# Turned heads and turned row maxima move to the three PSUM banks that ScalarE reads, and GpSimd divides by the softmax sums

## The edit

The transposes of the heads and of the maxima now take a place in the ring of three banks that ScalarE empties, and stand after the multiplication by the values instead of before it. ScalarE copies the turned heads with their sums, undivided, to `heads` (nine columns for each head), and negates the turned maxima. GpSimd raises all 64 sums of a group of four token tiles to the power -1 and multiplies (128x64 and 128x512 elements, 24 times) before the output projection's transpose, which reads its result. VectorE's two routines, `dve_heads` and `dve_turn`, are gone.

```diff
 def taken_places():            # the ring of three banks; the same entries leave reduced_places()
+    put("turn", 0, 0)
     for step in range(LAST_STEP):
             for e in range(4 * t, 4 * t + 4):
                 put("exp", u, e)
+            if t == LAG + 1:
+                put("turn", u, 1)
+            if t == LAG + KT + 1 and u + 1 < UNITS:
+                put("turn", u + 1, 0)
+        if step % KT == 2 and KT < step <= STEPS + 2:
+            put("heads", *divmod(step // KT - 1, 2))
...
-    heads = k.sb("heads_tokens", [P, 2, KT, C])
+    heads = k.sb("heads_tokens", [P, 2, KT, H, VC])
+    heads_recip, heads_norm = k.sb("heads_recip", [P, 4, H]), k.sb("heads_norm", [P, 4, C])
+    minus_one = k.sb("minus_one", [P, 4, H])
...
     def pool_parts(pool, u, half):
-        pool.wait_ge(drained, reduced["turn", u, half] + 1)
+        pool.wait_ge(taken, seat["turn", u, half] + 1)
...
+    def pool_heads(pool, n, b, h):
+        at, group = output_index[n, b, h], slice(h * 4, h * 4 + 4)
+        sums = heads[:, b % 2, group, :, :]
+        pool.wait_ge(taken, seat["heads", (n * B + b) * QUADS + QUADS - 1, h] + 1)
+        if at:
+            pool.wait_ge(taken, seat[("o_turn", *OUTPUTS[at - 1])] + 1)
+        link(pool, pool.tensor_tensor(heads_recip[:, :, :], sums[:, :, :, D], minus_one[:, :, :], op=ALU.pow))
+        pool.tensor_tensor(heads_norm[:, :, :].rearrange("p t (h d) -> p t h d", d=D), sums[:, :, :, 0:D],
+                           heads_recip[:, :, :].unsqueeze(3).to_broadcast([P, 4, H, D]),
+                           op=ALU.mult).then_inc(heads_normed, 1)
...
     def pool_between(pool, step):
             since = step - output_step(n, b, h)
+            if since == -6:
+                pool_heads(pool, n, b, h)
...
     def pe_turn(pe, u, half):
-        slot_free(pe, at)
+        bank = open_bank(pe, "turn", u, half)
         pe.wait_ge(row_maxed, u * 2 + half + 1)
-        pe.transpose(slots[at % 2][0:16, 0, 0:P], row_max[:, :], k.ident[:, :]).then_inc(filled, 1)
+        pe.transpose(bank[0:16, 0:P], row_max[:, :], k.ident[:, :]).then_inc(scored, 1)
...
+    def pe_heads(pe, hh):
+        bank = open_bank(pe, "heads", *divmod(hh, 2))
         pe.wait_ge(heads_sb, hh + 1)
         for t in range(4):
+            last = pe.transpose(bank[:, t * P:(t + 1) * P], heads_t[:, t * P:(t + 1) * P], k.ident[:, :])
+        last.then_inc(scored, 1)
...
     def pe_step(pe, u, t):
-        pe_turned(pe, u, t)
         if u or t:
             pe_pv(pe, u * UNIT_STEPS + t - 1)
+        if t == LAG + 1:
+            pe_turn(pe, u, 1)
+        if t == LAG + KT + 1 and u + 1 < UNITS:
+            pe_turn(pe, u + 1, 0)
...
     def pe_output_turn(pe, n, b, h):
-        pe.wait_ge(drained, reduced["heads", (n * B + b) * QUADS + QUADS - 1, h] + 1)
+        pe.wait_ge(heads_normed, output_index[n, b, h] + 1)
         for t in range(4):
-            last = pe.transpose(bank[:, t * P:(t + 1) * P], heads[:, b % 2, h * 4 + t, :], k.ident[:, :])
+            last = pe.transpose(bank[:, t * P:(t + 1) * P], heads_norm[:, t, :], k.ident[:, :])
...
+    def act_turned_heads(act, hh):
+        u, half = divmod(hh, 2)
+        block, quad = u // QUADS, u % QUADS
+        bank = take(act, "heads", u, half)
+        if block >= 2:
+            act.wait_ge(heads_normed, (block - 2) * 2 + half + 1)
+        act.activation(heads[:, block % 2, half * 4:half * 4 + 4, quad * 4:quad * 4 + 4, :],
+                       bank[:, :].rearrange("p (t j d) -> p t j d", t=4, d=32)[:, :, :, 0:VC],
+                       ACT.Copy).then_inc(taken, 1)
+
+    def act_turned_max(act, u, half):
+        bank = take(act, "turn", u, half)
+        if u * 2 + half:
+            act.wait_ge(max_parts, u * 2 + half)
+        act.activation(neg[:, :], bank[0:16, 0:P], ACT.Copy, scale=-1.0).then_inc(taken, 1)
```

More of the change, by code:

```diff
@@ L316, in reduced_places @@
         put("max", 0, m)
-        if m == MAX_PAIRS // 2 + 1:
-            put("turn", 0, 0)
     for u in range(UNITS):
@@ L324, in reduced_places @@
                     put("max", u + ahead, (t - LAG) % UNIT_STEPS * 2 + i)
[L325 to L333, removed]
     return place
@@ L388, in stages @@
     max_chain, scored, taken, pv = k.sem("max_chain"), k.sem("scored"), k.sem("taken"), k.sem("pv")
-    heads_sb, recips = k.sem("heads_sb"), k.sem("recips")
+    heads_sb, heads_normed = k.sem("heads_sb"), k.sem("heads_normed")
     weights_in, chain = k.sem("weights_in"), k.sem("pool_chain")
@@ L407, in stages @@
     neg_parts = k.sb("neg_parts", [16, 3, P], BF16)
-    recips_sb = [k.sb(f"recip{p}", [P, 4, 4]) for p in range(2)]
     ident_b = k.sb("ident_b", [P, P], BF16)
@@ L856, in pe_turn @@
     def pe_turn(pe, u, half):
-        at = reduced["turn", u, half]
-        slot_free(pe, at)
+        bank = open_bank(pe, "turn", u, half)
         pe.wait_ge(row_maxed, u * 2 + half + 1)
-        pe.transpose(slots[at % 2][0:16, 0, 0:P], row_max[:, :], k.ident[:, :]).then_inc(filled, 1)
[L863 to L867, removed]
+        pe.transpose(bank[0:16, 0:P], row_max[:, :], k.ident[:, :]).then_inc(scored, 1)
+    def pe_heads(pe, hh):
+        bank = open_bank(pe, "heads", *divmod(hh, 2))
         pe.wait_ge(heads_sb, hh + 1)
         for t in range(4):
[L870 to L882, removed]
+            last = pe.transpose(bank[:, t * P:(t + 1) * P], heads_t[:, t * P:(t + 1) * P], k.ident[:, :])
+        last.then_inc(scored, 1)
     def near_columns(u, t):
@@ L1105, in act_heads @@
         if hh:
-            act.wait_ge(filled, reduced["heads", (hh - 1) // 2, (hh - 1) % 2] + 1)
+            act.wait_ge(scored, seat[("heads", *divmod(hh - 1, 2))] + 1)
         act.activation(heads_t[:, :], heads_bank[:, :], ACT.Copy).then_inc(heads_sb, 1)
+    def act_turned_heads(act, hh):
[12 more added lines that the diff above has]
+        act.activation(neg[:, :], bank[0:16, 0:P], ACT.Copy, scale=-1.0).then_inc(taken, 1)
     def act_project_turn(act, n, b, h):
@@ L1238, in dve_row_max @@
                           maxes[u % 2][:, half, :, :, 1], op=ALU.max).then_inc(row_maxed, 1)
[L1240 to L1261, removed]
     def dve_step(dve, u, t):
@@ L1274, in dve_step @@
             dve_row_max(dve, u + 1, 0)
[L1275 to L1282, removed]
     def dve_stats(dve, n, b, h):
@@ L1446, in _ @@
             pool.memset(ones[:, :], 1.0).then_inc(ident_ready, 1)
+            link(pool, pool.memset(minus_one[:, :, :], -1.0))
             pool.wait_ge(weights_in, 14 * 16)
@@ L1470, in _ @@
                 act_project_v(act, *key)
+            act_turned_max(act, 0, 0)
             for step in range(LAST_STEP):
@@ L1477, in _ @@
                         act_exp(act, u, e)
+                    if t == LAG + 1:
+                        act_turned_max(act, u, 1)
+                    if t == LAG + KT + 1 and u + 1 < UNITS:
+                        act_turned_max(act, u + 1, 0)
+                if step % KT == 2 and KT < step <= STEPS + 2:
+                    act_turned_heads(act, step // KT - 1)
                 act_between(act, step)
@@ L1497, in _ @@
                     pe_pv(pe, STEPS - 1)
-                if step == STEPS + 2:
-                    pe_heads(pe, UNITS - 1, 1)
+                if step % KT == 2 and KT < step <= STEPS + 2:
+                    pe_heads(pe, step // KT - 1)
                 pe_between(pe, step)
@@ L1509, in _ @@
                     dve_row_max(dve, 0, 0)
-                    dve_turn(dve, 0, 0)
             for step in range(LAST_STEP):
@@ L1517, in _ @@
                         dve_route(dve, step, i)
-                if step == STEPS + 2:
-                    dve_heads(dve, UNITS - 1, 1)
                 dve_between(dve, step)
```

## What the kernel has to compute

```python
# stages 0 and 2 (on x normed twice), B=4, N=1024, H=16, D=8
attn = softmax(q @ k.T / sqrt(D))             # stage 1 adds compute_bias(N, N, table)
y = (attn @ v).transpose(0, 2, 1, 3).reshape(b, n, d) @ w_proj
x = x + y
# stages 0 and 2 only
x = x + moe_mlp(layernorm(x))                 # top 1 of 8 experts, 128 -> 512 -> 128, gelu
```

## The kernel as it stood

| | before |
|---|---|
| median of 3 runs | 3080.43 us (3077.77 to 3080.82) |
| the profiled execution, its own time | 3073.7 us |
| its span in the profile | 3071.9 us |
| TensorE busy | 2637.1 us (86%) |
| VectorE busy | 1987.4 us (65%) |
| ScalarE busy | 1961.8 us (64%) |
| GpSimd busy | 844.0 us (27%) |
| chain that ended last | PE 55%, DVE 23%, issue 7%, POOL 6%, ACT 4% |
| mean granted TensorE clock | 0.939 of full speed |

### Its profile

One profiled execution on the slowest core, in us unless ns is written; L12 is line 12 of the kernel. 1 busy time (PEld: TensorE's weight loads), 2 busy tenths in 40 slices (PEclk: granted clock), 3 DMA queues, 4 the chain that ended last, 5 costly groups with the idle time before them and its releaser, 6 DMA issues.

```text
span 3071.9 us, 48941 instructions
## 1 busy us (share of the span) xinstructions
PE 2637.1 (86%) x17868; PEld 977.4 (32%) x17868; DVE 1987.4 (65%) x3408; ACT 1961.8 (64%) x3629; POOL 844.0 (27%) x1073
## 2 busy tenths in 40 slices
PE   2268998898898899999999999999998899899835
PEld 1012222422422433443333333322223422423425
DVE  2356787478578566557777778778887487487100
ACT  1056777677777765766666666677777677677711
POOL 3024452342252240312422201203131032032042
PEclk9578999999999999999999999999999999999957
DMA  3412312611422532542332222201111312412315
GB/s 103 163 51 73 99 48 70 214 51 48 116 66 62 160 106 84 145 126 90 100 114 90 96 92 70 89 13 43 33 23 55 101 25 59 110 25 59 100 27 139
DMA packets 220968, 256.50 MB, mean 83 GB/s; under 512 B 24748, under 2 KB 176572, under 8 KB 215576
## 3 DMA queue, kind: packets, MB, share of 16 engines
q1 hardware_dynamic: 209464, 244.97, 26.5%
q0 software_dynamic: 11264, 8.40, 1.5%
HBM read 189.54 MB, written 76.14 MB: 86 GB/s over the span
## 4 chain that ended last, share of the span: by engine, by line
PE 55%; DVE 23%; issue 7%; POOL 6%; ACT 4%; SPq 3%; DMA 1%; POOLq 0%; ACTq 0%; DVEq 0%
DVE maxes L1205 19%; PE psum L927 16%; PE psum L900 9%; PE psum L915 7%; PE psum L845 6%; PE psum L1049 4%; PE psum L1038 3%; DVE biased L1210 2%; ACT probs L1100 2%; PE psum L870 2%; ACT L1100 1%; PE psum L965 1%; SPq L548 1%; SPq L544 1%; PE psum L988 1%
## 5 line engine op out<-in xcount | busy, mean ns | idle before, releaser
L1100 ACT ACTIVATE probs<-psum 128x512 f32<-128x512 f32 x3072 | 1612.7, 602 | 533.0 <-PE psum L900 316.0
L1205 DVE TENSOR_REDUCE maxes<-psum 128x2 f32<-128x1024 f32 x1216 | 1443.1, 1220 | 700.0 <-PE psum L845 697.5
L900 PE MATMUL psum<-q_staged,k_staged 51*128 51x512 bf16 (+1 forms) x3072 | 933.5, 387 | 144.9 <-ACT probs L1100 61.2
L927 PE MATMUL psum<-probs,v_ones 128*9 128x512 f32 x6144 | 822.6, 608 | 0.1
L845 PE MATMUL psum<-k_staged,q_staged 48*128 48x512 bf16 x3072 | 689.5, 392 | 87.8 <-DVE maxes L1205 45.1
L683 POOL CAST neg_parts<-neg_row_max 16x128 bf16<-16x128 f32 x96 | 26.8, 280 | 1928.3 <-DVE neg_row_max L1246 1928.3
L900 PEld LDWEIGHTS psum<-q_staged,k_staged 51*128 51x128 bf16 (+1 forms) x3072 | 231.4, 94 | 885.4 <-ACT probs L1100 580.0
L1210 DVE CUSTOM_DVE_ANT_0 biased<-psum,strips 128x512 bf16<-128x512 f32 x640 | 411.2, 687 | 152.5 <-PE psum L845 150.8
L845 PEld LDWEIGHTS psum<-k_staged,q_staged 48*128 48x128 bf16 x3072 | 155.0, 95 | 439.1 <-DVE maxes L1205 230.9
L915 PE MATMUL psum<-near,ident_b 128*128 128x320 bf16 (+2 forms) x1920 | 249.8, 266 | 0.0
L915 PEld LDWEIGHTS psum<-near,ident_b 128*128 128x128 bf16 x1920 | 146.4, 98 | 123.3 <-issue 103.7
(11 more groups left out here) (136 smaller groups left out, 1645.3 us busy)
## 6 DMA issues: line engine op xcount, KB each, us to landing
m_w<-in_w SPq DMA_DIRECT2D x240, 256.0 KB, 3.1
near<-bias_near SPq DMA_DIRECT2D x16, 1920.0 KB, 9.3
q_staged<-q_parts SPq DMA_DIRECT2D x96, 192.0 KB
k_staged<-k_parts SPq DMA_DIRECT2D x96, 192.0 KB
strips<-bias_strips SPq DMA_DIRECT2D x16, 1152.0 KB, 5.1
q_parts<-p_part SPq DMA_DIRECT2D x24, 384.0 KB, 3.5
k_parts<-p_part SPq DMA_DIRECT2D x24, 384.0 KB, 4.0
bias_cuts<-bias_window SPq DMA_DIRECT2D x4, 1920.0 KB
```

The lines of the kernel that those rows point to most:

```text
L900: mm_ = pe.matmul(bank[:, :], k.kst[p][rows_, j // 2, kt * P:(kt + 1) * P], k.qst[p][rows_, j // 2, half * HALF:(half + 1) * HALF], start= ...
L927: last = pe.matmul(heads_bank[32 * j:32 * j + VC, :], k.v[:, batch_of(u) * KT + kt, u % QUADS * 4 + j, :], probs[:, (kt % 2) * 4 + j, :], ...
L1100: act.activation(probs[:, (step % 2) * 4 + e % 4, :], bank[:, :], ACT.Exp).then_inc(taken, 1)
L1205: dve.reduce_max(maxes[u % 2][:, half, 2 * i:2 * i + 2, t, chunk], slot, AX.X).then_inc(drained, 1)
```

## Forecast, written ahead of the run

TensorE was taken to set the pace where the change acts. Its 59.5 us of waits removed, less 5 us for ScalarE's copies and 7 us for the division, gave about 47 us: 3033 us, range 3010 to 3105 us.

## Timing with the edit

New time over old: 1.0082, so slower.

| | before | after |
|---|---|---|
| median of 10 runs | 3077.43 us (3069.98 to 3082.10) | 3102.07 us (3098.89 to 3105.95) |
| ratio to before, 95% interval | | 1.0082 [1.0071, 1.0093] |
| the profiled execution, its own time | 3073.7 us | 3090.64 us |
| its span | 3071.9 us | 3088.7 us |
| TensorE busy | 2637.1 us | 2620.1 us |

The account below looks back on a forecast made before the run.

Parts of the forecast that it names:

- VectorE's slots make TensorE wait before the turns: Stages 0 and 2: transposes wait for slots VectorE's reductions still read; 34.4 + 25.1 = 59.5 us, which the change removes.
- 54.5 us forecast for the banks and ScalarE together: The 59.5 us of TensorE waits before heads and maxima taken away, less 5 us for ScalarE's copies.
- TensorE's own work unchanged: TensorE's work at the turns of heads and maxima, 65.8 + 26.6 us, stays.
- ScalarE's added copies: 96 copies of 144 columns and 96 of 128, each under 0.49 us, while TensorE makes the next scores; 5 us counted.
- most of the power's 1.04 us for 4 columns is a start-up cost: GpSimd's division then takes about 3 us and hides in six steps, save in the last block and stage 1.
- its term of 7 us: What GpSimd's division costs in all where it does not hide: the last block and stage 1.
- The 1.27 us counted for the multiplication: GpSimd's multiplication in each of the 24 divisions, beside a power of 64 columns.
- The strongest way to the other side: Power grows with columns to 13.4 us; division holds up TensorE, 110 us against gain of 55; time near 3135 us.
- the case it held less likely: A 15 us division behind the output's addition, ahead of its norm on GpSimd; slower by over 0.2% had chance 0.27.
- its main sum: 59.5 us of waits removed, less 5 for ScalarE's copies and 7 for GpSimd's division: about 47 us gained.

## Review

### Why the time ended on the other side

The main cause: GpSimd's power of 128x64 elements takes 10.6 us, and it stands in GpSimd's program order between the addition of a block's output and the norm of that output, for which TensorE waits. With the power replaced by a product of the same size (so that nothing is divided), and nothing else touched, the kernel took 3007.3 us against 3073.0 us of the kernel before (ratio 0.9775), where the change as made has a ratio of 1.0082. So the power costs 3.1%, some 94 us, and it eats a gain of some 69 us. In the traces, TensorE's idle time before the transposes of normed tokens is 94.7 us with the power and 31.0 us with the product, that before the first projections' transposes 48.0 and 40.6 us, and that for the maxima's way through memory 68.8 and 61.6 us: 78 of the 84 us by which the two spans differ. The other 5 us are busy time of TensorE, at a mean granted clock of 0.927 against 0.937; after one hold-up of 7 us the clock was 0.50 for 6 us. The changed kernel's profiled execution was 11 us below its median, so some 10 of the 94 us are in no trace.

Point by point:

- *VectorE's slots make TensorE wait before the turns, 59.5 us in all, and the change takes that away.* Right: the idle time fell to 3.0 us. The size of the gain was too small: with the cheap product it was 69 us (67 us in the spans), against 54.5 us forecast for the banks and ScalarE together. Of the 67 us, 44.8 are TensorE's idle time: 57 less before the turns, 12 more elsewhere. The other 22.0 us are its busy time, 2615.1 us against 2637.1 us. The prediction had TensorE's own work unchanged, and that holds for the turns themselves (92.4 and 92.2 us); why the engine's busy time as a whole fell is not shown.
- *ScalarE's added copies cost 5 us.* They took 0.29 and 0.27 us each, under the bound used, and 55 us of added ScalarE work did not keep the kernel from being 2.3% faster once the power was cheap. What they cost by themselves was not measured.
- *If most of the power's 1.04 us for 4 columns is a start-up cost, the division takes about 3 us and hides in its six steps, but for 7 us.* This step failed: the division took 11.7 us and did not hide, as norms stood behind it on GpSimd, and its term of 7 us in the sum measured 94 us. The rows before had the power at one size only, and they allowed both readings; I gave the likelier chance to the wrong one. 4, 16 and 64 columns took 1.04, 2.92 and 10.60 us: 159 ns for each further column, with 0.4 us to start (by the line through the first and the last size). The 1.27 us counted for the multiplication were those of an addition of the same size; the multiplication took 1.08 us, which changes nothing.
- *The strongest way to the other side: the power grows with its columns, to 13.4 us, and holds up TensorE by 9 us in 8 blocks behind the addition and ahead of the norm, and by 10 us in 4 more places.* This is what happened, with smaller sizes. The power took 10.6 us, and TensorE waited for the norm 5 to 12.5 us in seven places and 37.8 us in the last block, where 25.9 us of waiting stood before. In the four other places, before the projections, a wait of 10 us in each was forecast; all of them together grew by 10 us. The loss was 94 us where 110 were forecast. The gain was larger, so the time came to 3102 us where this way gave 3135.
- *The division stands behind the output's addition and ahead of its norm.* The prediction said so in the case it held less likely, and its main sum left it out for stages 0 and 2. The place counted and not the load: the same powers in four pieces, placed elsewhere, made GpSimd busier by 39 us and the kernel took 3003.3 us (ratio 0.9760). Length and place changed together there. With the division alone on GpSimd and the banks as before it took 3184.0 us (1.0357).

### What to carry to other kernels

An operation that the trace has at one small size is not costed for a larger one: work out both the flat and the linear price, and where they lie on different sides of the deadline, time the operation at the size that is needed before anything is built on it. On an engine that works in program order, ask of each long instruction what stands behind it and who waits for that; cut it into pieces and put them where the queue has nothing urgent. The engine's total busy time tells neither: GpSimd was busy 27% of the time before and 36% after the change. Here cutting and moving were done together, so which of the two is enough is open.

### What the runs showed of the hardware

- GpSimd's power costs 159 ns for each column of 128 partitions (the power of 4 columns has the exponent -0.5, those of 16 and 64 have -1). An ordinary operation of two tensors costs (1271 - 200) / 508 = 2.1 ns, from an addition of 512 columns and a product of 4: a power is 75 times as dear. The Trainium skill, "GPSIMD Engine Reference", section "Performance versus the Vector engine", has 4497 ns for an addition of 2048 columns, by an estimate from that figure 2.2 ns for each, and for that ordinary operation the rows agree.
- A VectorE product of two SBUF tensors can be held until GpSimd is done with a run of copies: with the division on VectorE and the banks moved, two products of 128x512 took 10.33 and 12.88 us against 0.69 us with GpSimd idle. It depends on what GpSimd runs: beside four of its scalings of 128x128 the product took 0.69 us too, and the scalings took 3.69 us instead of 3.13 us. The hold shows too in VectorE's small maximum of two SBUF tensors in the changed kernel, 1.16 us against 0.17 us, beside one of GpSimd's copies. In "GPSIMD Engine Reference", section "Specifications", the Trainium skill says that GpSimd shares its SBUF interfaces with VectorE and that VectorE instructions with two SBUF inputs contend for them. The trace agrees: the reductions, which read PSUM, kept their 1.2 us each beside the copies.
- A hold-up costs TensorE more than its own length: after 7 us idle the granted clock was 0.50 for 6 us, at which eight products of the weights with the values took 1.82 us instead of 0.97 us. Over the whole kernel this is small: with the power TensorE was busy 5 us longer than with the product in its place, and idle 79 us longer.
